# Split products for the folded output weights, and a scale vector made on VectorE instead of TensorE

## The chip, the cores and the metric

One core of one Trainium2 chip. The metric is the time of one launch on the device in microseconds (us). Each kernel is one program for five engines, each with its own instruction queue: TensorE (PE), VectorE (DVE), ScalarE (ACT), GpSimd (POOL) and SyncE (SP, which here only starts transfers). They meet through semaphores. Matmuls write to PSUM, which has eight banks of 128 x 512 fp32; everything else is in SBUF.

## The reference, cut to what matters

```python
mod = (silu(c) @ wmod).reshape(2, 6, 1, 512)
sa, ca, ga, sb, cb, gb = (mod[:, i] for i in range(6))
ga = sign(ga) * maximum(abs(ga), 0.25)          # the same for gb
h = layernorm(x) * (1 + ca) + sa                # x: 2 x 512 x 512, fp32
q = elu(h @ Wq.T + bq) + 1                      # 8 heads of 128 are used
out = (q @ M) / (q @ z + 1e-6)                  # per head; M: 8 x 128 x 128
x = x + ga * (repeat(out, 4) @ Wo.T)            # Wo: 512 x 4096
h = layernorm(x) * (1 + cb) + sb
x = x + gb * ffn(h)                             # base matmul, router softmax, rank-16 experts
```

ga and gb are the first and the second gate, sb and cb the second shift and the second scale.

## The kernel before, in words

Tokens are eight tiles of 128, four per batch. The program has a first part of 16 **units** (2 batches x 8 heads) and a second part of eight **steps** (one token tile each).

**Units.** Unit u computes the transposed queries of one head for a batch: `query` on PE (12 matmuls of 128 x 512, L1148), `exp_q` on ACT (relu and exp, L605 and L607), `sig_q` on DVE (L844). Values are split into a high fp32r part and a low remainder ("hi", "lo"), and a product is made of three fp32r matmuls (hi hi, hi lo, lo hi). Query heads are scaled (`q_norm`) and split by ACT (`q_hi`) with DVE (`q_lo`) for even heads and by POOL (`q_split`: L431, L433) for odd ones. POOL also splits the query weights (`wq_hi` L416, `wq_lo` L423).

**Output weights.** Four groups of Wo are summed in SBUF, in `wosum`, by accumulating transfers: two halves (4 heads each) of group 0 are loaded by SP's queue, and groups 1 to 3 are added by six transfers from POOL's queue (`wo_add`, L446), each of which waits for the one before it on its half. The last two are (3,0) and (3,1). `fold(h)` on PE then multiplies M of head h with wosum of head h as one fp32 matmul (L1199); ACT copies the high part (`mw_hi`, L633), DVE the low one (`mw_lo`, L883). Folds stand behind the queries of units 13 (heads 0, 1), 14 (2, 3) and 15 (4 to 7); fold(h) of h = 2 to 5 waits for mw_lo(h - 2), because it writes the same PSUM bank.

**Modulation.** The first gate's columns are made on DVE by multiply-and-sum passes over the transposed weights (`gate_part`, L837, units 4, 8 and 10), the second shift by POOL's products (`shift_product`, L466) and ACT's sums (`shift_add`). The second scale (item mod4) is four matmuls with 32 columns of silu(c) on PE in unit 14 (`mod_rows`, L1084), a copy on ACT, four transposes (`mod_transpose`, L1091) and a sum on DVE (`mod_finish`). The second gate (mod5) is made in the same way in step 0, and spread over partitions by two transfers (`gate_rows(1)`).

**Steps.** Step s projects tile s on PE (`project`, 24 matmuls, L1220, twice 12), DVE adds it to x (`attn_out`, L964, L966) and takes the statistics, POOL makes the reciprocal root and the shift (L389, L391, L396), ACT normalizes (`ln2_apply`, L580), PE transposes (`ln2_transpose`, L1127); ACT and DVE modulate and split. The feed-forward matmuls of tile s - 2 (L1236 to L1238) and the experts' of tile s - 3 (L1257) follow on PE. `ln2_transpose(0)` stands on PE behind the whole of `project(1)`, and `project(2)` behind it. On POOL, the splits of the feed-forward weights (L482 to L497) stand ahead of the statistics of step 0.

**Queues.** All orders are written by hand. The ring of three slots (`ITEMS`) carries the weights. SP waits for (2,0) before it loads mod4, and for (2,1) before fbias and mod5. On ACT a unit's own extra work stands ahead of its exp_q.

```python
def fold(h):
    if h % 4 == 0:
        pe.wait_ge(wo_in[G - 1][h // 4], 16)
    ...
    pe.matmul(ps_fold[h][:, :], mT[:, h, :], wosum[:, h, :], start=True,
              stop=True).then_inc(mw_done, 1)
```

Of the kernel before, what the change touches and what calls it, by code (L numbers as in the profile page):

```python
# [54 lines left out]
ITEMS = ["mod0", "mod1", "wq0", "wq1", "mod2", "mod3", "mod4", "mod5", "fw0", "fw1", "rb0", "rb1"]  # L55
LB_AT = 3 * HID
GROWS = (B + 1) * KC


def build(nc, x_d, c_d, wmod_d, wq_d, bq_d, z_d, wo_d, m_d, fw_d, lb_d, fb_d, map_d, out_d):  # L60
    with ExitStack() as ctx:
# [24 lines left out]
        ring = sb("ring", [P, RING, SLOT])  # L86
        mT = sb("mT", [P, HEADS, D])
        lb_hi = sb("lb_hi", [P, HID], F32R)
# [118 lines left out]
        srow_done, srow_ready, raw_ready = sem("srow_done"), sem("srow_ready"), sem("raw_ready")  # L207
        prod_ready, shift_sum = sem("prod_ready"), sem("shift_sum")
# [3 lines left out]
        full_dve = sem("full_dve")  # L212
        hn_ready, t_done, full_ready, hi_ready, lo_ready = sem("hn_ready"), sem("t_done"), sem("full_ready"), sem("hi_ready"), sem("lo_ready")
# [14 lines left out]
        wo_in = [[sem(f"wo_in{g}_{a}") for a in range(2)] for g in range(G)]  # L228
        mw_done, mwh_ready, mwl_ready = sem("mw_done"), sem("mwh_ready"), sem("mwl_ready")
# [29 lines left out]
        def _(sp):  # L259
            def released(name):  # L260
# [8 lines left out]
                elif name.startswith("mod"):  # L269
                    sp.wait_ge(mod_done, i - 3)  # L270
# [54 lines left out]
            for a in range(2):  # L325
                sp.dma_start(wosum[:, 4 * a:4 * a + 4, :], wo_d[0][:, a]).then_inc(wo_in[0][a], 16)
            load("mod3")
            sp.wait_ge(wo_in[2][0], 16)
            load("mod4")
            sp.wait_ge(wo_in[2][1], 16)  # L330
            sp.dma_start(fbias[:, :], fb_d.broadcast_to([P, FW])).then_inc(bias_in, 16)
            for name in ("mod5", "fw0", "fw1"):
                load(name)
            sp.dma_start(lb_raw, lb_d).then_inc(lb_in, 16)

            def gate_rows(g):
# [4 lines left out]
                sp.wait_ge(gate_out[g], 16)  # L341
                sp.dma_start(gate_rep[:, B * g:B * g + n // KC, :].rearrange("p b n -> p (b n)"),
# [27 lines left out]
        def _(pool):  # L370
# [27 lines left out]

            rstd(0, 0, 0, 2)
# [78 lines left out]
            for n in range(1, HEADS, 2):
                q_split(n)
# [51 lines left out]
        def _(act):  # L531
# [858 lines left out]
```

## Time and profile before

| | |
|---|---|
| median of 3 runs | 171.66 us (170.64 to 173.65) |
| the profiled execution, own time | 171.79 us |
| its span in the trace | 169.9 us |
| PE busy | 161.7 us, 95% of the span |
| DVE, POOL, ACT busy | 116.3, 97.7, 83.5 us |
| 16 DMA engines | about 1.0 busy from 25 us to 70 us, then mostly idle |

Times in the trace count from the start of the span. About 1.9 us of the execution's time lie outside of the span. Busy time of an engine says little alone: what matters is what PE waits for, and what stands between PE's waits. A record of a matmul is longer than what it costs in a row, since matmuls overlap; the chain's rows give the cost. An fp32 matmul has two records.

### The profile page before, as it was taken

The page shows a single profiled execution, that of the slowest core. Times are in us where ns is not written, and L with a number is a line of the kernel's source. Part 1 is how long each engine was busy: PE and PEld are TensorE (multiplying, and loading weights), DVE is VectorE, ACT ScalarE, POOL GpSimd, SP SyncE. Part 2 cuts the span into 40 slices and gives each one's busy share as a digit, 9 for nine tenths or more (in the row PEclk, how much of TensorE's full clock was granted, in tenths as well). Part 3 has the DMA queues.
Part 4 walks back from the last instruction along what each step waited for, and adds up shares of the span by engine and source line. Part 5 has one row for each costly group of instructions (what it writes and reads, how often), then busy time and mean ns, then how long its engine had stood idle before and what let it go on. Part 6 is the DMA issues. An engine that isn't in the chain of part 4 may idle for free.

```text
span 169.9 us, 2506 instructions
## 1 busy us (share of the span) xinstructions
PE 161.7 (95%) x848; PEld 126.7 (75%) x848; DVE 116.3 (68%) x272; ACT 83.5 (49%) x178; POOL 97.7 (58%) x123
## 2 busy tenths in 40 slices
PE   6999999899999988999999999999999999999992
PEld 2565588788577653565488898898988989889992
DVE  3756589965989875366125799677666677667763
ACT  3034574699868465358111881643542515437620
POOL 3677789799901393509952269999244292537000
PEclk9999999999999999999999999999999999999999
DMA  6999969899999999973001950000101010010105
GB/s 172 294 373 405 418 270 417 291 208 214 212 193 251 249 240 259 344 237 123 0 8 29 405 233 21 0 0 2 66 0 62 2 62 4 3 58 0 62 0 185
DMA packets 7811, 27.07 MB, mean 159 GB/s; under 512 B 1628, under 2 KB 1904, under 8 KB 5880
## 3 DMA queue, kind: packets, MB, share of 16 engines
q1 hardware_dynamic: 6648, 20.63, 32.5%
q0 software_dynamic: 864, 6.29, 18.5%
q8 instruction: 6, 0.10, 0.2%
q10 hardware_dynamic: 288, 0.01, 0.1%
q14 instruction: 5, 0.04, 0.1%
HBM read 24.78 MB, written 2.14 MB: 158 GB/s over the span
## 4 chain that ended last, share of the span: by engine, by line
PE 58%; DMA 28%; POOL 5%; SPq 3%; DVE 2%; issue 1%; DVEq 0%; ACT 0%
PE bank L1220 26%; DMA wosum<-wo_dram 14%; DMA ring<-wmod_dram 8%; DMA ring<-wq_dram 6%; PE bank L1236 5%; PE bank L1238 5%; PE bank L1237 5%; PE bank L1199 4%; PE bank L1148 3%; PE bank L1257 3%; PE bank L1127 2%; SPq L302 2%; POOL gate_rep L466 2%; POOL WQ L423 2%; POOL ring L466 1%
## 5 line engine op out<-in xcount | busy, mean ns | idle before, releaser
L1148 PE MATMUL bank<-HT,WQ 128*128 128x512 f32 x192 | 48.4, 400 | 0.8 <-ACT HT L562 0.7
L1148 PEld LDWEIGHTS bank<-HT,WQ 128*128 128x128 f32 x192 | 35.0, 188 | 12.1 <-issue 3.5
L562 ACT ACTIVATE bank<-bank,mods 128x128 f32<-128x128 f32 (+1 forms) x39 | 17.0, 485 | 20.8 <-PE bank L1127 19.5
L1220 PE MATMUL bank<-MW_hi,ql 128*128 128x512 f32 x64 | 25.0, 391 | 0.0
L1236 PE MATMUL bank<-WQ,HT 128*128 128x328 f32 x64 | 21.2, 331 | 0.0
L1238 PE MATMUL bank<-WQ,HT 128*128 128x328 f32 x64 | 20.0, 313 | 0.0
L605 ACT ACTIVATE et<-bank,bqs 128x512 f32<-128x512 f32 x16 | 11.0, 687 | 16.9 <-PE bank L1148 16.5
L844 DVE SCALAR_TENSOR_TENSOR sig<-bank,bqs,et 128x512 f32<-128x512 f32 x16 | 11.9, 747 | 10.4 <-ACT et L607 10.3
L964 DVE TENSOR_TENSOR et<-bank,gate_rep 128x512 f32<-128x512 f32 x8 | 5.5, 690 | 14.5 <-PE bank L1220 14.5
L389 POOL TENSOR_SCALAR rs<-mv 128x1 f32<-128x1 f32 (+2 forms) x11 | 2.6, 241 | 21.7 <-DVE mv L755 21.4
L1237 PE MATMUL bank<-HT 128*128 128x328 f32 x48 | 15.0, 312 | 0.0
L580 ACT ACTIVATE hn<-x_sb,rs 128x512 f32<-128x512 f32 x8 | 6.5, 815 | 16.0 <-POOL rs L396 16.0
L1220 PEld LDWEIGHTS bank<-MW_hi,ql 128*128 128x128 f32 x64 | 12.0, 188 | 2.6
L767 DVE TENSOR_TENSOR HT<-bank,HT 128x512 fp32r<-128x512 f32 x16 | 11.0, 685 | 3.5 <-ACT bank L562 1.7
L1220 PE MATMUL bank<-MW_hi,HT 128*128 128x512 f32 x32 | 12.9, 403 | 0.0
L1220 PE MATMUL bank<-MW_hi,WQ 128*128 128x512 f32 x32 | 12.6, 393 | 0.0
L1220 PE MATMUL bank<-MW_lo,HT 128*128 128x512 f32 x32 | 12.5, 391 | 0.0
L1220 PE MATMUL bank<-MW_lo,WQ 128*128 128x512 f32 x32 | 12.5, 390 | 0.0
L753 DVE BATCH_NORM_STATS2 stat<-x_sb 128x6 f32<-128x512 f32 x16 | 11.0, 687 | 2.1 <-DMA x_sb<-x_dram 1.8
L1236 PEld LDWEIGHTS bank<-WQ,HT 128*128 128x128 f32 x64 | 12.1, 188 | 0.1
L1238 PEld LDWEIGHTS bank<-WQ,HT 128*128 128x128 f32 x64 | 12.0, 188 | 0.0
L446 POOL DMA_DIRECT2D wosum<-wo_dram x6 | 5.8, 966 | 10.7 <-DMA wosum<-wo_dram 10.6
(158 smaller groups left out, 358.3 us busy)
## 6 DMA issues: line engine op xcount, KB each, us to landing
wosum<-wo_dram POOLq DMA_DIRECT2D x6, 1024.0 KB, 12.2
ring<-wmod_dram SPq DMA_DIRECT2D x4, 1024.0 KB, 12.8
x_sb<-x_dram SPq DMA_DIRECT2D x8, 256.0 KB, 7.5
ring<-wmod_dram SPq DMA_DIRECT2D x4, 512.0 KB, 8.7
wosum<-wo_dram SPq DMA_DIRECT2D x2, 1024.0 KB, 11.7
ring<-rscr SPq DMA_DIRECT2D x2, 1024.0 KB, 5.3
out_dram<-x_sb SPq DMA_DIRECT2D x7, 256.0 KB, 2.0
ring<-fw_dram SPq DMA_DIRECT2D x2, 655.0 KB, 9.8
```

The source lines that it names most:

```text
L562: return act.activation(dst, src, ACT.Identity, bias=shift, scale=scale)
L580: act.activation(ln_tile(TILES + t), x_sb[:, t, :], ACT.Identity, bias=rs[:, 1, 2, t:t + 1], scale=rs[:, 1, 1, t:t + 1]).then_inc(hn_ready, 1)
L605: act.activation(et[:, u % 2, :], q_bank(u)[:, :], ACT.Relu, bias=bqs[:, 2, h:h + 1], scale=-1.0).then_inc(neg_ready, 1)
L753: dve.bn_stats(stat[:, t, layer, :], x_sb[:, t, :]).then_inc(st_ready, 1)
L767: dve.tensor_tensor(dst[1], full, dst[0].bitcast(F32), ALU.subtract).then_inc(lo_ready, 1)
L844: dve.scalar_tensor_tensor(out=sig[b][:, h, :], in0=q_bank(u)[:, :], scalar=bqs[:, 1, h:h + 1], in1=et[:, u % 2, :], op0=ALU.add, op1=ALU. ...
L1148: ins = pe.matmul(q_bank(u)[:, :], WQ[:, w, h, k, :], HT[:, b, half, k, :], start=(half == 0 and k == 0 and w == 0), stop=(half == 1 and k ...
L1199: pe.matmul(ps_fold[h][:, :], mT[:, h, :], wosum[:, h, :], start=True, stop=True).then_inc(mw_done, 1)
L1220: ins = pe.matmul(o_bank(t)[:, :], lhs, MW[w][:, h, :], start=(h == 0 and a == 0 and w == 0), stop=(h == HEADS - 1 and a == 1))
L1236: pe.matmul(dst, h2[:, t % 2, 0, k, :], fhi[:, k, cols], start=False, stop=False, skip_group_check=True)
L1237: pe.matmul(dst, h2[:, t % 2, 0, k, :], flo(k)[:, cols], start=False, stop=False, skip_group_check=True)
L1238: ins = pe.matmul(dst, h2[:, t % 2, 1, k, :], fhi[:, k, cols], start=False, stop=(k == KC - 1), skip_group_check=True)
```

## The change

It edits six things.

1. **Fold.** M and wosum are split into high and low fp32r parts, and each fold is three fp32r matmuls. `wo_hi(h)` on ACT copies wosum's head h (units 12: heads 0, 1; 13: heads 2 to 4; 14: heads 5 to 7, each ahead of the unit's exp_q), `wo_lo(h)` on POOL subtracts. POOL splits M in two instructions of 128 x 1024. mT_hi lies in the memory of gate_rep, so `gate_rows(0)` waits for all folds.
2. **Second scale (mod4)** is made by eight `cb_part` passes of DVE (multiply and sum, as gate_part) behind the last mw_lo and in step 0; PE has no matmuls or transposes for it. Their second operand is silu(c) in PSUM, written by ACT (`silu_bank`). The later gate_parts also read it from PSUM.
3. **Second gate (mod5)** takes mod4's place in unit 14 and 15 on PE; its columns and its transpose (`gate_cols(1)`, `gate_transpose(1)`) come right behind the last mw_lo and in step 0.
4. **Loads.** Group 0 of Wo is loaded ahead of mod2, M and mod3; `wo_add(1, ...)` is issued between the query weight splits of heads 5 and 6; mod5 waits for (2,1), and fbias, fw0 and mod4 for (3,0).
5. **First layernorm** of tiles 6 and 7 is applied by ACT in unit 3 (DVE did it in unit 4), with a shift from POOL.
6. **Small ones.** `attn_out` writes its product back to the PSUM bank in place of et, so project(t) waits for x2_ready. silu rows are transposes in place of matmuls. q_norm of heads 14 and 15 comes later in step 2.

The diff, cut to its core:

```diff
+WO_STEPS = {12: (0, 1), 13: (2, 3, 4), 14: (5, 6, 7)}
-ITEMS = ["mod0", "mod1", "wq0", "wq1", "mod2", "mod3", "mod4", "mod5", "fw0", "fw1", "rb0", "rb1"]
+ITEMS = ["mod0", "mod1", "wq0", "wq1", "mod2", "mod3", "mod5", "mod4", "fw0", "fw1", "rb0", "rb1"]
...
             sp.dma_start(zin[:, :], z_d).then_inc(z_in, 16)
+            for a in range(2):
+                sp.dma_start(wosum[:, 4 * a:4 * a + 4, :], wo_d[0][:, a]).then_inc(wo_in[0][a], 16)
             load("mod2")
...
             load("mod3")
-            sp.wait_ge(wo_in[2][0], 16)
-            load("mod4")
             sp.wait_ge(wo_in[2][1], 16)
+            load("mod5")
+            sp.wait_ge(wo_in[3][0], 16)
             sp.dma_start(fbias[:, :], fb_d.broadcast_to([P, FW])).then_inc(bias_in, 16)
-            for name in ("mod5", "fw0", "fw1"):
+            for name in ("fw0", "mod4", "fw1"):
                 load(name)
...
+            def wo_lo(h):
+                pool.wait_ge(woh_ready, h + 1)
+                pool.tensor_tensor(MW[1][:, h, :], wosum[:, h, :], MW[0][:, h, :].bitcast(F32), ALU.subtract).then_inc(wol_ready, 1)
...
+            def wo_hi(h):
+                act.wait_ge(wo_in[G - 1][h // 4], 16)
+                act.activation(MW[0][:, h, :], wosum[:, h, :], ACT.Copy).then_inc(woh_ready, 1)
...
+            def cb_part(n):
+                b, k = divmod(n, KC)
+                if n == 0:
+                    landed(dve, "mod4")
+                    dve.wait_ge(psrow_ready, 2 * B)
+                if 1 <= n <= KC:
+                    dve.wait_ge(cb_ready, n)
+                dve.scalar_tensor_tensor(out=turned("mod4", k) if b else bank[3][:, :], in0=turned("mod4", k), scalar=1.0,
+                                         in1=ps_t[b][:, :], op0=ALU.mult, op1=ALU.mult,
+                                         accum_out=mods[:, 3, k, b:b + 1]).then_inc(cb_ready, 1)
...
             def fold(h):
-                if h % 4 == 0:
-                    pe.wait_ge(wo_in[G - 1][h // 4], 16)
+                pe.wait_ge(wol_ready, h + 1)
                 if h == 0:
-                    pe.wait_ge(m_in, 16)
+                    pe.wait_ge(raw_ready, KC * B)
+                    pe.wait_ge(ml_ready, 1)
                     pe.wait_ge(lo_ready, TILES)
...
-                pe.matmul(ps_fold[h][:, :], mT[:, h, :], wosum[:, h, :], start=True,
-                          stop=True).then_inc(mw_done, 1)
+                for i, (m, w) in enumerate(((mT_hi, 0), (mT_hi, 1), (mT_lo, 0))):
+                    ins = pe.matmul(ps_fold[h][:, :], m[:, h, :], MW[w][:, h, :], start=(i == 0), stop=(i == 2))
+                ins.then_inc(mw_done, 1)
...
                 if s == 0:
                     den(1, 1)
-                    mod_rows(5)
+                    gate_transpose(1)
```

POOL's queue from its last two accumulating transfers to the feed-forward weights, before (L446 is wo_add, L431 and L433 are q_split):

```order
L446 DMA wosum<-wo_dram 128x2048 x3
L431 TENSOR_SCALAR HT<-sig 128x512
L433 TENSOR_TENSOR ql_49<-sig,HT 128x512
L431 TENSOR_SCALAR HT<-sig 128x512
L433 TENSOR_TENSOR ql_49<-sig,HT 128x512
L431 TENSOR_SCALAR HT<-sig 128x512
L433 TENSOR_TENSOR ql_49<-sig,HT 128x512
L431 TENSOR_SCALAR HT<-sig 128x512
L433 TENSOR_TENSOR ql_49<-sig,HT 128x512
L482 MEMSET WQ 128x4
```

And the same place after the change (L467 is wo_lo, L512 and L514 split M):

```order
L472 DMA wosum<-wo_dram 128x2048 x2
L512 TENSOR_SCALAR mT_hi<-mT 128x1024
L514 TENSOR_TENSOR mT_lo<-mT,mT_hi 128x1024
L452 TENSOR_SCALAR HT<-sig 128x512
L454 TENSOR_TENSOR ql_49<-sig,HT 128x512
L467 TENSOR_TENSOR MW_lo<-wosum,MW_hi 128x512 x2
L452 TENSOR_SCALAR HT<-sig 128x512
L454 TENSOR_TENSOR ql_49<-sig,HT 128x512
L467 TENSOR_TENSOR MW_lo<-wosum,MW_hi 128x512 x6
L452 TENSOR_SCALAR HT<-sig 128x512
L454 TENSOR_TENSOR ql_49<-sig,HT 128x512
L452 TENSOR_SCALAR HT<-sig 128x512
```

Eight subtractions and the two instructions for M have come in between the last transfer and the last two q_splits.

ACT's queue from unit 13 on before (L605 and L607 are exp_q, L614 q_hi, L633 mw_hi, L542 the copy of mod4's rows):

```order
L605 ACTIVATE et<-bank,bqs 128x512
L607 ACTIVATE et<-et 128x512
L614 ACTIVATE HT<-sig 128x512
L633 ACTIVATE MW_hi<-bank 128x512 x2
L605 ACTIVATE et<-bank,bqs 128x512
L607 ACTIVATE et<-et 128x512
L614 ACTIVATE HT<-sig 128x512
L542 ACTIVATE mrow<-bank,msk 128x512
L633 ACTIVATE MW_hi<-bank 128x512 x2
```

And from unit 13 on after the change (L681 is wo_hi, L652 and L654 exp_q, L661 q_hi, L685 mw_hi, L584 the copy of mod5's rows):

```order
L681 ACTIVATE MW_hi<-wosum 128x512 x3
L652 ACTIVATE et<-bank,bqs 128x512
L654 ACTIVATE et<-et 128x512
L661 ACTIVATE HT<-sig 128x512
L685 ACTIVATE MW_hi<-bank 128x512 x2
L681 ACTIVATE MW_hi<-wosum 128x512 x3
L652 ACTIVATE et<-bank,bqs 128x512
L654 ACTIVATE et<-et 128x512
L661 ACTIVATE HT<-sig 128x512
L584 ACTIVATE mrow<-bank 128x512
L685 ACTIVATE MW_hi<-bank 128x512 x2
```

Of the eight copies of wosum two stand ahead of unit 12's exp_q, and three each ahead of those of units 13 and 14. In unit 14 three of them now lie between mw_hi and exp_q.

## Rows read from the trace of the kernel before

**Rows 1.** The page, busy time of each engine.

```profile
PE 161.7 (95%) x848; PEld 126.7 (75%) x848; DVE 116.3 (68%) x272; ACT 83.5 (49%) x178; POOL 97.7 (58%) x123
```

**Rows 2.** Waits of PE: total, times, longest.

```profile
PE bank L1199 <- DMA wosum<-wo_dram: 1.5, 1, 1.5
...
PE bank L1116 <- DVE sig L761: 0.6, 1, 0.6
```

**Rows 3.** The chain in order of time: start, us, what.

```profile
39.65 10.91 DMA wosum<-wo_dram
...
50.85 13.52 DMA wosum<-wo_dram
64.41 1.98 PE bank L1199 x4
...
76.48 3.43 PE bank L1199 x8
...
80.35 2.75 PE bank L1220 x12
83.10 1.00 PE bank L1162 x8
84.10 0.86 PE bank L1084 x8
...
93.98 0.44 PE bank L1127 x4
```

**Rows 4.** Windows: length, busy PE, PEld, DVE, ACT, POOL, clock, DMA share, GB/s.

```profile
20.00:25.00 5.00, 4.90 (x21) 3.73 (x21) 4.18 (x9) 3.26 (x6) 3.58 (x5) 1.00 0.75 299
25.00:30.00 5.00, 5.00 (x25) 4.09 (x24) 4.67 (x8) 2.23 (x4) 4.58 (x7) 1.00 0.97 403
30.00:35.00 5.00, 4.37 (x28) 3.64 (x27) 5.00 (x12) 3.61 (x6) 3.73 (x4) 1.00 0.92 270
35.00:40.00 5.00, 5.00 (x24) 4.14 (x23) 2.91 (x5) 4.72 (x8) 4.94 (x5) 1.00 1.03 213
...
60.00:65.00 5.00, 3.50 (x15) 2.42 (x14) 3.21 (x5) 3.41 (x6) 4.74 (x5) 1.00 1.02 248
```

**Rows 5.** Timeline of ACT in unit 13 and in step 0.

```profile
62.95 0.69 ACT L605 ACTIVATE et<-bank,bqs 128x512 f32<-128x512 f32 x1 [1.35 <-PE bank L1148]
...
64.21 0.61 ACT L614 ACTIVATE HT<-sig 128x512 fp32r<-128x512 f32 x1
...
91.80 0.81 ACT L580 ACTIVATE hn<-x_sb,rs 128x512 f32<-128x512 f32 x1 [6.17 <-POOL rs L396]
```

**Rows 6.** Timeline of DVE: at the start, and in unit 8.

```profile
9.68 0.55 DVE L761 TENSOR_SCALAR sig<-x_sb,mv,rs 128x512 f32<-128x512 f32 x1 [0.59 <-POOL rs L391]
...
42.89 3.22 DVE L837 SCALAR_TENSOR_TENSOR ring<-ring,gate_rep 128x512 f32<-128x512 f32 x1
...
46.04 0.69 DVE L837 SCALAR_TENSOR_TENSOR bank<-ring,gate_rep 128x512 f32<-128x512 f32 x1
```

**Rows 7.** Timeline of SP's queue where (2,1) has landed.

```profile
57.60 0.33 SPq L331 DMA_DIRECT2D fbias<-fb_dram  x1
```

**Rows 8.** Timeline of POOL: start, us, line, operation.

```profile
31.10 1.99 POOL L446 DMA_DIRECT2D wosum<-wo_dram  x2
...
61.06 0.62 POOL L431 TENSOR_SCALAR HT<-sig 128x512 fp32r<-128x512 f32 x1
61.76 1.30 POOL L433 TENSOR_TENSOR ql<-sig,HT 128x512 fp32r<-128x512 f32 x1
...
76.54 0.10 POOL L482 MEMSET WQ<- 128x4 f32 x1 [5.14 <-PE bank L1148]
...
86.16 1.30 POOL L497 TENSOR_TENSOR WQ<-ring,lb_hi 128x512 fp32r<-128x512 f32 x1
90.43 0.19 POOL L389 TENSOR_SCALAR rs<-mv 128x1 f32<-128x1 f32 x1 [2.98 <-DVE mv L755]
```

**Rows 9.** Tile wosum: its transfers, from issue to landing.

```profile
DMA to landing us min/median/max: 8.3/12.2/13.5
```

More of the change, by code:

```diff
@@ L268, in released @@
                     sp.wait_ge(shift_sum, KC * B)
-                elif name.startswith("mod"):
-                    sp.wait_ge(mod_done, i - 3)
+                elif name == "mod4":
+                    sp.wait_ge(cb_ready, KC * B)
+                elif name == "mod5":
+                    sp.wait_ge(mod_done, 1)
                 elif name.startswith("wq"):
@@ L648, in bias_init @@
                 elif t == TILES - 2:
-                    act.wait_ge(og_ready, TILES)
+                    act.wait_ge(x2_ready, TILES)
                 else:
@@ L681, in _ @@
                 if u == 15:
-                    mod_evac(4)
+                    mod_evac(5)
+                if u == 8:
+                    for b in range(B):
+                        silu_bank(b, False)
                 for n in SHIFT_PARTS.get(u, ()):
@@ L688, in _ @@
                     r_rows(0)
+                for h in WO_STEPS.get(u, ()):
+                    wo_hi(h)
                 if u == 12:
@@ L700, in _ @@
                 if s == 0:
+                    for b in range(B):
+                        silu_bank(b, True)
+                    gate_row(1)
                     den_rows(1)
-                    mod_evac(5)
-                if s == 1:
-                    gate_row(1)
                 if s in (2, 3):
@@ L925, in _ @@
                     gate_cols(0)
-                if u in (3, 4):
-                    apply(2 * u - 2)
-                    apply(2 * u - 1)
+                if u == 3:
+                    apply(4)
+                    apply(5)
                 if u == 8:
@@ L955, in _ @@
                 mw_lo(h)
-            mod_finish(3)
+            gate_cols(1)
+            for n in range(KC):
+                cb_part(n)
+            cb_finish(0)
+            for n in range(KC, KC + 2):
+                cb_part(n)
             def attn_out(t):
@@ L1020, in _ @@
                     recip_cols()
-                    gate_cols(1)
+                    for n in range(KC + 2, B * KC):
+                        cb_part(n)
+                    cb_finish(1)
                 if s == TILES - 1:
@@ L1027, in _ @@
                     ln2_lo(s - 1)
-                for n in {1: range(8, 12), 2: range(12, 16)}.get(s, ()):
+                for n in {1: range(8, 12), 2: range(12, 14)}.get(s, ()):
                     q_norm(n)
@@ L1103, in silu_row @@
                 for k in range(KC):
-                    ins = pe.matmul(ps_main[b][:, k * P:(k + 1) * P], sct[:, k, b:b + 1].broadcast_to([P, P]), ident[:, :],
-                                    start=True, stop=True, skip_group_check=True)
+                    ins = pe.transpose(ps_main[b][:, k * P:(k + 1) * P], sct[:, k, b:b + 1].broadcast_to([P, P]), ident[:, :])
                 ins.then_inc(srow_done, 1)
             def ln1_transpose(t):
-                pe.wait_ge(hn_ready, t + 1)
+                if t in ACT_LN1:
+                    pe.wait_ge(hn_act, ACT_LN1.index(t) + 1)
+                else:
+                    pe.wait_ge(hn_ready, t + 1 - sum(a < t for a in ACT_LN1))
                 if t >= TPB:
@@ L1209, in project @@
                     if t >= 2:
-                        pe.wait_ge(og_ready, t - 1)
+                        pe.wait_ge(x2_ready, t - 1)
                 if t == 0:
@@ L1294, in _ @@
                 if u == 14:
-                    mod_rows(4)
+                    mod_rows(5)
                 if u == 4:
@@ L1304, in _ @@
                 if u == 15:
[L1305 removed]
+                    mod_transpose(5)
                 if 10 <= u < 14:
@@ L1362 @@
     turned = arr("L0_wmod").reshape(HID, 6, KC, P).transpose(1, 3, 2, 0)
-    whole = [turned[2], turned[3], wmod[4], wmod[5]]
+    whole = [turned[2], turned[3], turned[4], wmod[5]]
     dram = {
```

112 lines of the change are left out of this document (74 added, 38 removed).

## The prediction

> **What bounds the kernel now.** I read the page's busy times first. PE is busy for 95% of the span [rows 1], so work taken from PE counts, and work that moves to DVE, ACT or POOL counts only where PE comes to wait for it. Then the waits of PE: from 20 us on there are two of size, 1.5 us in front of the first fold (L1199), for a transfer into wosum, and 0.6 us in front of a transpose of the first layernorm (L1116), for DVE [rows 2]. The chain confirms it: the accumulating transfers (2,0) and (3,0), 10.91 and 13.52 us, lead to the fold at 64.41, and from there PE alone carries the chain for 97 us [rows 3]. The windows say why the transfers are slow: from 25 us on the 16 DMA engines are full. Plain loads run at 403 GB/s (25 to 30 us), accumulating ones at 213 GB/s (35 to 40 us) with the same engines full [rows 4]. So a 1.05 MB half costs 4.9 us of all engines when accumulated, and 2.6 us when only loaded.
>
> The change must then be read in three places: what PE loses, when (3,0) and (3,1) land, and what ACT and POOL must do between these landings and PE's next need.
>
> **PE's sum.** A fold is 3.43 us / 4 = 0.86 us now [rows 3]. A 512-column fp32r matmul is 2.75 us / 12 = 0.23 us [rows 3], three are 0.69: 8 x 0.17 = 1.4 us less. The second set of `mod_rows` in step 0 goes (0.86 us), and its four transposes with it (0.44 us, as the four at 93.98) [rows 3]: 1.3 us. `gate_transpose` only moves. ACT's layernorm of tiles 6 and 7 can end the 0.6 us in front of L1116: ACT has two 0.81 us instructions more in unit 3 [rows 5], DVE two fewer; nearly all 0.6 counts. The wait of 1.5 us may go [rows 2]. Together 1.4 + 1.3 + 0.6 + 1.5 = 4.8 us is the most that PE can win.
>
> The silu rows as transposes save up to 0.9 us of PE before 9 us, but the transposes of tiles 2 and 3 wait behind DVE's apply that starts at 9.68 for POOL [rows 6], and this does not move: 0, with 0 to 0.9 as bounds. DVE's gate_part at 42.89 took 3.22 us beside POOL's products, against 0.69 us alone [rows 6]; with the operand in PSUM it should take 0.69. That frees 2.5 us of DVE in unit 8, where PE does not wait: 0 to 0.3.
>
> **When (3,0) lands, T30.** Now at 64.4 (PE starts then). The work of the DMA engines ahead of it changes so: mod4 (2.6 us) goes behind it and mod5 (2.6 us) comes ahead of it, which is even. fbias and the start of mod5, which SP issued from 57.60 on [rows 7], go behind it. In 60 to 65 us the engines moved 1.24 MB, where 1.07 would be accumulation alone (213 GB/s) [rows 4]; solving for the mix, 0.37 MB or 0.9 us was plain load, some 1.2 us from 57.6 to 64.4. And the first accumulations are issued some 3.5 us before the present 31.10 [rows 8], behind head 5's split. But that is into engines that are 0.97 and 0.92 busy [rows 4]: what it wins is the idle share, at most 0.15 + 0.4 us there, plus up to 1.25 us of the window 20 to 25 (0.75) if the new order of loads fills it. I take 1.5 us of these 1.8. T30 = 64.4 - 1.2 - 1.5 = **61.7**. (3,1) follows 4.9 us of engine work later, plus a share of fbias: T31 = T30 + 5.4 = 67.1; the transfers take up to 13.5 us when they share [rows 9].
>
> **POOL's chain from T30.** wo_hi(0), 0.6; eight wo_lo at 1.30, the form at 61.76 [rows 8], 10.4; the three q_splits behind wo_lo(0), 0.62 + 1.30 and their gap each [rows 8], 6.1; the feed-forward splits, 76.54 to 87.46, 10.9 [rows 8]; then the statistics of step 0, from 90.43 to ACT's start at 91.80 [rows 5, 8], 1.3, and ln2_apply(0) with its hand-over, 0.9 [rows 5]. Sum 30.2: `ln2_transpose(0)` can start at T30 + 30.2 = 91.9. Now POOL is through at 87.46 and idles for 2.98 us [rows 8], so this cover is used up.
>
> **ACT's chain from T31.** wo_hi(4) stands ahead of exp_q(13), and mw_hi(0), on which fold(2) waits, behind it. In order: wo_hi(4) 0.6, exp_q 1.26 (62.95 to 64.21) and q_hi 0.55 [rows 5], mw_hi twice 1.1, wo_hi three times 1.65, exp_q and q_hi 1.85, the copy of mod5's rows 0.55, mw_hi(2, 3) 1.15, mw_lo 0.7: 9.4, and then fold(4) can start. Four folds 2.8 and four transposes 0.44: project(0) at T31 + 12.7. Then project(0), 5.5, den 1.0, a transpose and turnarounds 0.25, project(1) 5.5 (four times the 12 matmuls in all) [rows 3]: `ln2_transpose(0)` at T31 + 25.0 = 92.1.
>
> Both chains give some 92.0. It now starts at 93.9 (the chain's 93.98, with a record before it) [rows 3], so the gain is **1.9 us**, and not 4.8. Behind this place nothing is added to a step that PE would feel: DVE's last two cb_parts (0.7 us each, with one operand in PSUM) [rows 6] lie in step 0, where DVE idles, and the later waits on x2_ready instead of og_ready come 0.7 us after an event that has 5 us to spare. gate_rows(0) waits for fold(7), some 79 us, and takes under 5 us of the 7 that are left. The gain then stays to the end: 171.66 - 1.9 = 169.76, say 169.7 us. The profiled execution (171.79) stands 0.13 above the median, which I leave out.
>
> A rule to weigh: DVE's q_lo has two SBUF inputs, and in units 13 to 15 it now meets runs of wo_lo. The row at 42.89 shows what such a run can do: 3.22 us in place of 0.69, until POOL's products ended [rows 6]. The Trainium skill (SBUF — State Buffer, Who interferes with whom) says that such an instruction and one of GpSimd that reads SBUF exclude one another for their whole length; the trace agrees with its 3.22 us. Applied to each q_lo beside a run of wo_lo, the rule gives rival C.
>
> **The rivals.**
>
> *A, PE's whole sum counts.* Then mod5, issued only once (2,1) has landed, stays behind (3,0), which lands 2.6 us earlier, T30 = 59.1. POOL's chain gives 89.3, ACT's 89.5 with T31 = 64.5: 4.4 to 4.6 us less, up to PE's 4.8. Time 167.0. For it: fbias, issued at the same place now, left few bytes ahead of (3,0). Against it: in 55 to 60 us the engines are full in any case. Chance 0.27.
>
> *B, my forecast*, one chain or the other binds at about 92. Chance 0.47.
>
> *C, DVE is held by POOL.* q_lo(2) waits until wo_lo(4) ends and q_lo(4) until wo_lo(7) ends, each up to 3.2 - 0.7 = 2.5 us [rows 6]. Then mw_lo(0), mw_lo(2) and fold(4) come up to 1.5 us later on ACT's chain, 93.6 in place of 92.1: 0.3 us gain, 171.4. Chance 0.13.
>
> *D, slower: ACT is parked.* If (3,1) lands where it can now, 57.9 + 13.5 = 71.4 [rows 7, 9], ACT stands at wo_hi(4) with exp_q(13) and mw_hi(0) behind it, and PE at fold(2). `ln2_transpose(0)` at 71.4 + 25.0 = 96.4: 2.5 us more, 174.2. It decides from T31 = 68.9 on; with C on top, 175.7. For it: T31 is only 1.8 us under that point, and fw0 and mod4 now load beside (3,1). Against it: (3,1) has less ahead of it than now. Chance 0.13.
>
> **How the numbers follow.** The time is B's, 169.7. B's own range is T30 within 1.5 us, 168.2 to 171.2. The range reaches to A's 167.0 with a little under it, and into D: 166.7 to 173.2. About 2% is what a measurement of this kernel can tell from no change, so the bounds are 168.2 and 175.1. Faster: A's 0.27 less its upper edge, and the lower edge of B: 0.28. Slower: only D with C on top: 0.06. Same: 0.66.
>
> **What would show it.** Right: the trace has T30 near 61.7 and T31 near 67 (start of the first and of the fifth wo_hi on ACT); ACT and POOL without idle time from there to 78 us; the folds 0.69 us each; POOL's feed-forward splits ending near 89 in place of 87.5; ln2_transpose(0) near 92, with a small wait of PE on ACT; each step behind it as long as now. Wrong: T30 at 59 with PE never waiting (A); a q_lo of over 2 us (C); an idle time of ACT of over 2 us in front of wo_hi(4) and of PE in front of fold(2) (D). A wait of PE in any of steps 2 to 7 that is not there now would show that the steps do feel the change, which my sum excludes.

## The result and the profile after

| | before | after |
|---|---|---|
| median | 171.15 us (170.36 to 173.65, 4 runs) | 172.53 us (172.24 to 174.08, 4 runs) |
| profiled execution, its span | 171.79, 169.9 us | 172.56, 170.8 us |
| PE busy | 161.7 us, 95% | 157.9 us, 92% |
| DVE, POOL, ACT busy | 116.3, 97.7, 83.5 us | 125.5, 111.5, 89.8 us |

The ratio after / before is 1.010, with a 95% interval of 1.005 to 1.016. The change makes the kernel about 1% slower, where 169.7 us (1% faster) was forecast. It is inside the 2% called "no change" ahead of time, but on the other side of zero. Ratios and their intervals compare the fast executions alone, the medians of the tables take in all of them, and of the traces only e1's is of a slow execution (176.19 us).

The page, busy time of each engine, answers to [rows 1]:

```profile
PE 157.9 (92%) x836; PEld 126.0 (74%) x836; DVE 125.5 (73%) x287; ACT 89.8 (53%) x191; POOL 111.5 (65%) x135
```

PE did lose 3.8 us of work. The waits of PE (who waits, for whom: total, times, longest) say where it went; they answer to [rows 2]:

```profile
PE bank L1214 <- ACT hn L627: 1.7, 1, 1.7
...
PE bank L1183 <- DVE gcol L894: 1.5, 1, 1.5
PE bank L1151 <- DMA ring<-wmod_dram: 1.4, 2, 1.1
PE bank L1183 <- DVE gcol L890: 1.0, 1, 1.0
PE bank L1345 <- DVE rrow L1079: 0.7, 1, 0.7
PE bank L1235 <- DVE sig L922: 0.5, 1, 0.5
```

The fold's 1.5 us and the first layernorm's 0.6 us of [rows 2] are gone. In their place stand `ln2_transpose(0)` (L1214) 1.7 us, the second gate's transpose (L1183, for L894) 1.5 us, the first gate's transpose (L1183, for L890) 1.0 us, and the experts' matmuls `lora(0)` (L1345) 0.7 us. The 1.4 us at L1151 lie ahead of 12 us: the silu rows are done sooner, and PE then waits for the first modulation weights. Set against the starts of the same PE work before:

| PE's work | before | after | difference |
|---|---|---|---|
| first matmul of project(0) | 80.10 | 77.78 | -2.32 |
| ln2_transpose(0) | 93.82 | 93.45 | -0.37 |
| lora(0) | 113.43 | 114.00 | +0.57 |
| ln2_transpose(7), the last | 156.02 | 156.67 | +0.65 |

So 2.3 us had been won when the steps began, 2.0 of them were lost in step 0, although its `mod_rows` and transposes (1.3 us) are gone, and another 0.9 by the experts' first matmul. The first difference is rough: e3, below, differs from the changed kernel only in step 2, and there project(0) starts at 76.87. The loss in step 0 is firm: from project(0) to `ln2_transpose(0)` it is 15.67 us here, 15.56 in e3 and 13.72 before. The chain of work in order of time (start, us, what) shows step 0 no longer carried by PE; it answers to [rows 3]:

```profile
78.49 0.68 DVE MW_lo L961
79.30 0.88 DVE gcol L888
80.20 1.22 DVE gcol L889
81.45 1.52 DVE gcol L890
83.09 0.75 DVE bank L870 x2
...
86.26 1.30 issue
87.56 1.29 DVE ring L870 x4
88.86 0.62 DVE bank L1047
...
91.24 0.36 DVE rcol L942
91.62 1.41 DMA rscr<-rcol
93.05 4.65 DMA ring<-rscr
97.72 3.59 DVE sig L952 x4
...
109.65 1.84 DVE sig L952 x2
...
114.00 1.02 PE bank L1345 x6
```

From 78.5 to 114.0 us the chain is DVE's queue and what it feeds: the gate's columns, six `cb_part` passes, `attn_out(0)` (L1047), the reciprocals of the denominators (L942), their way out to memory and back (rb0), and the q_norms (L952) that need them. In [rows 3] PE alone carried this stretch.

The DVE timeline of that stretch (start, us, engine, line, operation, out<-in) has the reason:

```profile
79.09 0.18 DVE L887 TENSOR_REDUCE gcol<-bank 128x8 f32<-128x32 f32 x1
79.30 0.87 DVE L888 TENSOR_SCALAR gcol<-gcol 128x8 f32<-128x8 f32 x1
80.20 1.21 DVE L889 SCALAR_TENSOR_TENSOR gcol<-gcol 128x8 f32<-128x8 f32 x1
81.45 1.51 DVE L890 SCALAR_TENSOR_TENSOR gcol<-gcol 128x8 f32<-128x8 f32 x1
82.99 0.18 DVE L894 RECIPROCAL gcol<-gcol 128x4 f32<-128x4 f32 x1
...
86.22 1.43 DVE L877 TENSOR_SCALAR mods<-mods 128x4 f32<-128x4 f32 x1
```

and POOL's timeline beside it:

```profile
78.84 2.56 POOL L531 TENSOR_SCALAR WQ<-ring 128x1310 fp32r<-128x1310 f32 x2
...
82.88 3.17 POOL L535 TENSOR_TENSOR HT<-ring,WQ 128x655 fp32r<-128x655 f32 x2
85.98 1.64 POOL L535 TENSOR_TENSOR WQ<-ring,WQ 128x655 fp32r<-128x655 f32 x1
...
88.30 1.30 POOL L540 TENSOR_TENSOR WQ<-ring,lb_hi 128x512 fp32r<-128x512 f32 x1
91.23 0.19 POOL L404 TENSOR_SCALAR rs<-mv 128x1 f32<-128x1 f32 x1 [1.63 <-DVE mv L820]
```

Three passes over eight columns take 0.87, 1.21 and 1.51 us, and `cb_finish` over four columns 1.43. Each ends as one of POOL's splits ends: L888 at 80.17, half way through the two L531; L889 at 81.41, with the second; L890 at 82.96, with the first L535, 82.9; L877 at 87.65, with the one from 85.98, 87.62. In the kernel before the same passes ran from 90.9 us, when POOL had long finished its splits, and took 0.17 us each (its DVE timeline):

```profile
90.88 0.17 DVE L813 TENSOR_SCALAR gcol<-gcol 128x8 f32<-128x8 f32 x1
...
91.28 0.17 DVE L815 SCALAR_TENSOR_TENSOR gcol<-gcol 128x8 f32<-128x8 f32 x1
```

POOL's one-column statistics ran beside them there (L391, 90.71 to 91.29) and held none; why they do not is not shown.

Last, ACT's timeline at the landings, beside the forecasts of 61.7 and 67.1:

```profile
58.96 1.16 ACT L681 ACTIVATE MW_hi<-wosum 128x512 fp32r<-128x512 f32 x2 [1.82 <-DMA wosum<-wo_dram]
...
66.06 0.63 ACT L681 ACTIVATE MW_hi<-wosum 128x512 fp32r<-128x512 f32 x1 [2.80 <-DMA wosum<-wo_dram]
```

### The profile page after: what moved, and what is told of

It reads as the page before. It is cut to its first block, busy times and chain, and to the rows that moved or that the text cites. A ratio compares the mean times of both kernels' runs of the same rounds, so it can differ in the third digit from the quotient of the medians.

```text
span 170.8 us, 2532 instructions
## 1 busy us (share of the span) xinstructions
PE 157.9 (92%) x836; PEld 126.0 (74%) x836; DVE 125.5 (73%) x287; ACT 89.8 (53%) x191; POOL 111.5 (65%) x135
## 4 chain that ended last, share of the span: by engine, by line
PE 52%; DVE 26%; DMA 8%; ACT 5%; issue 4%; SPq 1%; POOL 1%; DVEq 0%; ACTq 0%
PE bank L1235 17%; PE bank L1308 13%; DMA ring<-wmod_dram 5%; PE bank L1326 4%; PE bank L1324 4%; DVE sig L952 4%; PE bank L1325 4%; PE bank L1345 3%; DMA ring<-rscr 3%; DVE bank L870 2%; DVE sig L922 2%; PE bank L1287 2%; PE bank L1249 2%; ACT et L652 2%; DVE gcol L889 2%
## 5 line engine op out<-in xcount | busy, mean ns | idle before, releaser
L627 ACT ACTIVATE hn<-x_sb,rs 128x512 f32<-128x512 f32 x8 | 6.5, 812 | 16.5 <-POOL rs L411 16.5
L652 ACT ACTIVATE et<-bank,bqs 128x512 f32<-128x512 f32 x16 | 10.9, 684 | 7.1 <-PE bank L1235 6.7
L404 POOL TENSOR_SCALAR rs<-mv 128x1 f32<-128x1 f32 (+2 forms) x11 | 2.1, 191 | 19.0 <-DVE mv L820 18.7
L1308 PE MATMUL bank<-MW_hi,HT 128*128 128x512 f32 x32 | 12.7, 398 | 0.0
L467 POOL TENSOR_TENSOR MW_lo<-wosum,MW_hi 128x512 fp32r<-128x512 f32 x8 | 11.1, 1406 | 0.8 <-ACT MW_hi L681 0.8
L654 ACT ACTIVATE et<-et 128x512 f32<-128x512 f32 x16 | 10.1, 632 | 0.5
## 6 DMA issues: line engine op xcount, KB each, us to landing
wosum<-wo_dram SPq DMA_DIRECT2D x2, 1024.0 KB, 11.7
```

What stands on the lines that cost most here:

```text
L467: pool.tensor_tensor(MW[1][:, h, :], wosum[:, h, :], MW[0][:, h, :].bitcast(F32), ALU.subtract).then_inc(wol_ready, 1)
L652: act.activation(et[:, u % 2, :], q_bank(u)[:, :], ACT.Relu, bias=bqs[:, 2, h:h + 1], scale=-1.0).then_inc(neg_ready, 1)
L654: act.activation(et[:, u % 2, :], et[:, u % 2, :], ACT.Exp, scale=-1.0).then_inc(e_ready, 1)
L1308: ins = pe.matmul(o_bank(t)[:, :], lhs, MW[w][:, h, :], start=(h == 0 and a == 0 and w == 0), stop=(h == HEADS - 1 and a == 1))
```

## The experiments

The theory after the result, theory 1, has two parts. (a) DVE's short passes wait out POOL's splits, some 3 us in all around 79 to 83 us. (b) Behind them six `cb_part` passes (four of 0.8 us, two of 0.6) stand ahead of `attn_out(0)` and of the reciprocals on DVE's in-order queue, and PE feels both, at `ln2_transpose(0)` and, through rb0, at `lora(0)`. The first rival: one of PE's new waits is the loss, and goes when its cause goes. The second: POOL's 14 us more are, wherever they lie. Each run was timed in rounds with the kernel before (medians of before: 171.18 for e1 to e5, 171.60 for e6 to e9, 171.93 for e10 to e12), and each of these three sets ran on another chip. Across the sets ratios are compared, not medians.

| run | edit | median us | ratio to before (95%) |
|---|---|---|---|
| after | | 172.53 | 1.010 (1.005 to 1.016) |
| e1 | three cb_parts ahead of attn_out(0), not six | 173.44 | 1.011 (1.007 to 1.016) |
| e2 | gate_transpose(1) behind the whole of project(0) | 173.27 | 1.010 (1.001 to 1.020) |
| e3 | q_norm of heads 14, 15 where it was | 172.36 | 1.0045 (0.9995 to 1.0095) |
| e5 | second gate's raw columns in PSUM | 170.59 | 0.998 (0.994 to 1.002) |
| e6 | parts 2 and 3 undone | 169.46 | 0.988 (0.979 to 0.996) |
| e7 | e5, first gate's sign in PSUM | 169.57 | 0.987 (0.979 to 0.995) |
| e8 | e5, POOL's statistics ahead of its last splits | 169.23 | 0.986 (0.978 to 0.993) |
| e9 | e3, e5, e7 and e8 together | 168.93 | 0.982 (0.973 to 0.991) |
| e10 | e6 with the mends of e3, e7, e8 | 169.04 | 0.986 (0.978 to 0.995) |
| e11 | e6 with fp32 folds | 170.62 | 0.993 (0.989 to 0.997) |
| e12 | e9 with fp32 folds | 168.20 | 0.978 (0.974 to 0.983) |

### e1: attn_out(0) ahead of three passes

```diff
-            for n in range(KC):
-                cb_part(n)
-            cb_finish(0)
-            for n in range(KC, KC + 2):
+            for n in range(3):
                 cb_part(n)
...
                     recip_cols()
-                    for n in range(KC + 2, B * KC):
+                    cb_part(3)
+                    cb_finish(0)
+                    for n in range(KC, B * KC):
```

> Only three of VectorE's eight cb_parts stay ahead of attn_out(0), the other five come behind the reciprocal columns. Theory 1 (VectorE's in-order queue held attn_out(0), which started at 88.8 us with its tile ready near 86.1): attn_out(0) starts near 86.2, PE's wait of 1.69 us in front of ln2_transpose(0) shrinks to 0.2 to 0.4, and PE is 1.3 to 1.5 us earlier at that transpose. Rival (POOL's weight splits, which end at 89.6, bind ln2_transpose(0)): it stays later than 92.5 and at most 0.9 us is won there. On what is left at the end, two theories part: if each wait of PE counts by itself, the time falls by 1.3 to 1.5 us against the changed kernel; if VectorE's chain from the reciprocal columns over the load of rb0 to the query scaling and lora(0) binds in step 3, lora(0) stays within 0.5 us of 114.0, PE waits 1.5 to 2 us in front of it instead of 0.74, and the time falls by under 0.5 us.

PE's waits in e1:

```profile
PE bank L1344 <- DVE rrow L1076: 2.0, 1, 2.0
...
PE bank L1182 <- DVE gcol L894: 1.4, 1, 1.4
```

The wait at `ln2_transpose(0)` is gone, as it should be once `attn_out(0)` isn't late. But nothing is won (1.011): the wait at `lora(0)` grew from 0.7 to 2.0 us. In its trace DVE's gate columns begin 2.7 us later than in the changed kernel's (81.82 against 79.09), from work ahead of the edit, so only who waits for whom and distances are read from it, not starts. Counted from the second gate's transpose, `ln2_transpose(0)` comes 8.7 us behind it in place of 10.2, and `lora(0)` 30.7 in place of 30.8. Taking away one wait shows the next one; the first rival falls for this wait.

The edit has a price of its own, though. rb0 is loaded into mod4's place in the ring, which the last cb_part sets free, and the edit puts five of them behind the reciprocals. e1's chain:

```profile
93.81 2.43 DVE ring L870 x8
...
96.31 4.30 DMA ring<-rscr
```

rb0's load starts as the last pass ends (96.24), 3.4 us behind the reciprocals, where it was 1.5 us behind them in the changed kernel. So e1 shows that the way through rb0 binds `lora(0)`, and not what six passes ahead of `attn_out(0)` cost by themselves.

### e2: the gate's transpose later

```diff
                     den(1, 1)
-                    gate_transpose(1)
                 project(s, last[:2])
                 project(s, last[2:])
+                if s == 0:
+                    gate_transpose(1)
```

On ACT the copy of the denominators also moves ahead of the gate's row.

> gate_transpose(1) stands behind the whole of project(0) on PE, and ACT copies the denominators ahead of the gate row. The wait of 1.46 us in front of that transpose goes. Theory 1 (VectorE's queue is the bound in step 0): attn_out(0) starts where it did, near 88.8, the wait in front of ln2_transpose(0) grows from 1.69 to about 3.1 us, and the time stays within 0.3 us of the changed kernel. Rival (each wait of PE counts by itself): 1.4 us faster. The denominators leave about 1.5 us earlier, which only helps if the reciprocal columns were waiting for them; by theory 1 they wait for VectorE.

PE's waits in e2:

```profile
PE bank L1214 <- ACT hn L627: 2.9, 1, 2.9
```

The 1.5 us at the second gate's transpose are gone, and `ln2_transpose(0)` now waits 2.9 in place of 1.7. The ratio is that of the changed kernel. `attn_out(0)` starts at 88.34 us, nearly as late as before the edit (88.78). So PE's early start there was worth nothing: DVE decides when `ln2_transpose(0)` may start. The first rival falls for this wait as well.

### e3: q_norm of heads 14 and 15 back in its place

```diff
-                for n in {1: range(8, 12), 2: range(12, 14)}.get(s, ()):
+                for n in {1: range(8, 12), 2: range(12, 16)}.get(s, ()):
...
-                if s == 2:
-                    q_norm(14)
-                    q_norm(15)
```

> The scaling of query heads 14 and 15 goes back in step 2 to where it was, ahead of the routing of tile 0. Theory 1: it took 1.9 us of VectorE between the routing of tile 0 and attn_out(3), so hw_lo(0) moves ahead by what it frees; PE's wait of 0.74 us in front of lora(0) goes in whole or in part, 0.3 to 0.7 us faster. Rival (the late reciprocal columns and rb0's late landing alone make that wait, the place of the two scalings does not matter): no difference over 0.2 us, the wait stays at 0.7 us.

The wait at `lora(0)` falls from 0.74 to 0.32 us, the others stay (1.3 at the gate, 1.7 at `ln2_transpose(0)`). The ratio, 1.0045, is 0.6% under the changed kernel's, but the two intervals overlap (from 1.005 to 1.0095): a small gain that is likely, and not shown by itself.

### e5: one operand in PSUM

The second gate's raw columns, and their scaled values after them, are kept in eight columns of a PSUM bank instead of in SBUF. No instruction is removed.

```diff
                 raw, sign, lim = gcol[:, 0, :, :], gcol[:, 1, :, :], gcol[:, 0, :, :]
+                if g:
+                    dve.wait_ge(mwl_ready, HEADS)
+                    raw = lim = bank[4][:, 0:B * KC].rearrange("p (b k) -> p b k", b=B)
```

> In gate_cols(1) the raw values lie in PSUM instead of SBUF, so none of its operations reads two operands from SBUF. Theory of the lock (its 8-column operations took 0.87, 1.21 and 1.51 us in place of 0.17 because each waited for the end of a GpSimd instruction that reads SBUF): each takes 0.2 us or less, gate_cols(1) ends near 80.4 instead of 83.1, PE does not wait in front of gate_transpose(1), the cb_parts and attn_out(0) come up to 2.5 us earlier, both waits of PE (1.46 and 1.69 us) shrink, 1 to 2 us faster unless the chain to lora(0) binds. Rival (the operations were slow for another reason, such as the wait between dependent instructions): their durations stay near 1 us and nothing moves.

DVE's timeline in e5:

```profile
78.32 0.17 DVE L891 TENSOR_SCALAR gcol<-bank 128x8 f32<-128x8 f32 x1
78.52 0.17 DVE L892 SCALAR_TENSOR_TENSOR bank<-bank,gcol 128x8 f32<-128x8 f32 x1
78.73 0.17 DVE L893 SCALAR_TENSOR_TENSOR gcol<-bank,gcol 128x8 f32<-128x8 f32 x1
...
82.46 0.62 DVE L877 TENSOR_SCALAR mods<-mods 128x4 f32<-128x4 f32 x1
...
84.21 0.69 DVE L1050 TENSOR_TENSOR bank<-bank,gate_rep 128x512 f32<-128x512 f32 x1
```

The same three passes, all beside POOL's L531 (77.35 to 79.93), take 0.51 us instead of 3.59. `cb_finish(0)` (L877), which the edit leaves alone, is still held, 0.62 us. The wait at the gate's transpose is gone, `attn_out(0)` (L1050) starts at 84.21 instead of 88.78, and the wait at `lora(0)` with it. The ratio goes from 1.010 to 0.998, the intervals don't meet: 1.2%, some 2 us, by where eight columns lie. That is part (a), as far as it is the gate's passes, shown by removing it. Apart from the added wait, which is met by then, the PSUM operands are the only thing that differs. The Trainium skill (SBUF — State Buffer, Who interferes with whom) says so: a VectorE instruction with at most one SBUF input, outside its two-port modes, doesn't contend with GpSimd. It also counts the plain `tensor_scalar` among the operations that can enter such a mode; L888 and L877, with one SBUF input each, took 0.87 and 1.43 us beside POOL, which agrees.

What is left at `ln2_transpose(0)` in e5 has another cause. POOL's timeline:

```profile
86.88 1.29 POOL L540 TENSOR_TENSOR WQ<-ring,lb_hi 128x512 fp32r<-128x512 f32 x1
88.25 0.19 POOL L404 TENSOR_SCALAR rs<-mv 128x1 f32<-128x1 f32 x1
```

and PE's:

```profile
90.47 0.66 PE L1217 MATMUL bank<-ident,hn 128*128 128x128 f32 x4 [1.65 <-ACT hn L627]
```

DVE's statistics were there at 86.6, and POOL took them up only at 88.25, right behind its last split. This is the chain from T30 of the prediction: it was there all along, hidden by a later one on DVE.

### e6: second scale and second gate as before

Parts 2 and 3 are undone; the split folds, the order of loads (but for mod4 and mod5, which change places) and parts 5 and 6 stay.

```diff
+                    mod_rows(4)
...
-                    gate_transpose(1)
+                    mod_rows(5)
...
-                    for n in range(KC + 2, B * KC):
-                        cb_part(n)
-                    cb_finish(1)
+                    gate_cols(1)
```

> The changed kernel with its parts 2 and 3 undone: the second scale is again made on TensorE in unit 14, the second gate in step 0, and there are no cb_parts; split folds, loads and the rest stay changed. Theory 1 (parts 2 and 3 cost more on VectorE than they save on PE): PE has 1.3 us more work but no wait at a gate transpose in step 0; project(0) starts near 77.8 and project(1) near 85.8, attn_out(0) starts when its tile is ready, ln2_transpose(0) near 91.5 to 92 (POOL's splits end at 89.6 and bind it), 1.5 to 2.5 us faster than the changed kernel. Rival (the loss comes from parts 1 and 4, the split folds and the order of loads): it stays within 0.5 us of the changed kernel or gets slower by the 1.3 us of PE's work.

It has 1.0 us more of PE's work (158.9 busy) and a span 4.1 us shorter than the changed kernel (166.7). PE doesn't wait at `ln2_transpose(0)`, at the second gate's transpose, nor at `lora(0)` beyond 0.2 us. The ratio of 0.988 against 1.010 shows that parts 2 and 3 together cost about 2.2% (some 3.9 us; the two intervals don't meet), and that the rest of the change gains 1.2%. POOL is as busy as in the changed kernel (111.9 us), so its 14 us more are not the loss by themselves: the second rival falls.

### e7, e8, e9: the mends

e7 puts the first gate's sign into PSUM:

```diff
+                if g == 0:
+                    sign = ps_mod[:, 2 * P:2 * P + B * KC].rearrange("p (b k) -> p b k", b=B)
```

> As e5_gate_psum, and gate_cols(0) keeps its sign in PSUM too, so its 8-column operations do not read two operands from SBUF either, beside POOL's split of M. Theory of the lock: the operation that took 1.33 us takes 0.2, and PE's wait of 0.7 to 1.0 us in front of gate_transpose(0) goes. But ACT waits 1.8 us for (3,0) behind it, and POOL's chain starts from there, so by theory 1 with POOL as the next bound at most 0.3 us of it arrives at the end. Rival (waits of PE add up): 0.7 us faster than e5_gate_psum.

In the changed kernel the second of these passes took 1.33 us, beside POOL's split of M (1.34 us from 54.26); its DVE timeline:

```profile
54.30 1.33 DVE L889 SCALAR_TENSOR_TENSOR gcol<-gcol 128x8 f32<-128x8 f32 x1
```

DVE's timeline in e7:

```profile
53.79 0.16 DVE L894 SCALAR_TENSOR_TENSOR gcol<-gcol,bank 128x8 f32<-128x8 f32 x1
53.99 0.16 DVE L895 SCALAR_TENSOR_TENSOR gcol<-gcol,bank 128x8 f32<-128x8 f32 x1
```

The wait at the first gate's transpose (1.0 us in the changed kernel, 0.7 in e5) is gone. PE spends some of it at fold(2) and fold(4) (0.4 and 0.5 us), and 1.7 us at `ln2_transpose(0)` as in e5. The ratio is 1.1% under e5's, but the intervals just overlap.

e8 moves POOL's statistics of step 0 ahead of its last three splits:

```diff
             for k in range(KC):
+                if k == KC - 1:
+                    rstd(3, 1, 0, 1)
+                    shift(0)
```

> As e5_gate_psum, and POOL does the root and the shift of step 0 ahead of its last three splits (3.6 us of them), which nobody needs before the first feed-forward matmul near 98 us. Theory (POOL's queue is the next bound at ln2_transpose(0), as the prediction's chain had it): PE's wait of 1.65 us in front of it falls to 0.3 or less and ln2_transpose(0) starts near 89; 1.2 to 1.6 us faster than e5_gate_psum, about 169.2 us. Rival (the load of rb0, which waits for the reciprocal columns and the last cb_part, binds step 2 and 3 instead): PE waits in front of lora(0) or project(4) for what was won, under 0.5 us faster.

POOL's timeline in e8:

```profile
83.37 1.61 POOL L538 TENSOR_TENSOR HT<-ring,WQ 128x655 fp32r<-128x655 f32 x1
88.59 0.19 POOL L404 TENSOR_SCALAR rs<-mv 128x1 f32<-128x1 f32 x1 [3.60 <-DVE mv L824]
```

POOL now waits 3.6 us for DVE, and PE's wait at `ln2_transpose(0)` falls from 1.65 only to 1.02 us: DVE's queue binds again. One of its items is `cb_finish(0)`, which has no PSUM operand and took 1.60 us here beside that L538 (83.41 to 85.01), where 0.17 is its time alone.

What e7 and e8 each add to e5 is shown by their waits only. Their ratios are 1.1% and 1.2% under e5's, which was timed in another set, but their spans (167.8 and 167.9 us) are longer than e5's (166.8).

e9 has e7's and e8's edits on top of e5, and e3's order of q_norm.

> e5, e7 and e8 together, and the scaling of heads 14 and 15 back in its old place. If the theory is whole, PE has no wait above 0.4 us behind the first 10 us, and the time is the old sum: 4.8 us less PE work and waits than before, less what the folds wait for (3,0): about 168.5 us, 2.7 us under the kernel before. If rb0 binds, it stays above 169.5 us.

PE's waits in e9:

```profile
PE bank L1293 <- DVE MW_lo L970: 0.4, 1, 0.4
...
PE bank L1220 <- ACT hn L631: 0.2, 1, 0.2
```

`ln2_transpose(0)` starts at 89.25 us with a wait of 0.16, against 93.45 in the changed kernel and 93.82 before. The ratio is 0.982 (0.973 to 0.991): the change with its waits mended is faster than the kernel before. It is not mended whole: both cb_finish are still held, 1.21 and 1.28 us, and no run moves them to PSUM.

### e10, e11, e12: what each part is worth

e10 is e6 with e9's mends. e11 and e12 are e6 and e9 with the fp32 folds of before:

```diff
-                for i, (m, w) in enumerate(((mT_hi, 0), (mT_hi, 1), (mT_lo, 0))):
-                    ins = pe.matmul(ps_fold[h][:, :], m[:, h, :], MW[w][:, h, :], start=(i == 0), stop=(i == 2))
-                ins.then_inc(mw_done, 1)
+                pe.matmul(ps_fold[h][:, :], mT[:, h, :], wosum[:, h, :], start=True, stop=True).then_inc(mw_done, 1)
```

> The changed kernel with parts 2 and 3 undone (second scale by PE's matmuls, second gate in step 0, as before), and with the three mends that e9 has: the first gate's sign in PSUM, POOL's statistics of step 0 ahead of its last three feed-forward splits, and q_norm of heads 14 and 15 with 12 and 13. Theory 1 (the eight multiply-and-sum passes can only be worth PE's 1.3 us of mod_rows and transposes, and in e9, where PE waits 0.16 us at ln2_transpose(0), they are at last worth it): this run is 1.3 us over e9, that is about 170.2 with e9 at 168.9. Theory 2 (what the passes save on PE they give back elsewhere even when mended, by DVE's order around attn_out(0)): this run is level with e9 or below, 168.5 to 169.0, since e6 without mends is already at 169.5 and had 0.7 us of waits at the first gate's transpose to lose.

PE's timeline in e10, then in e9:

```profile
90.59 0.60 PE L1215 MATMUL bank<-ident,hn 128*128 128x128 f32 x4
```

```profile
89.25 0.66 PE L1220 MATMUL bank<-ident,hn 128*128 128x128 f32 x4 [0.16 <-ACT hn L631]
```

At this place e9 is 1.34 us ahead, which is the 1.3 us of PE's work that part 2 takes away. Of the spans 0.9 us are left (166.7 against 165.8), and of the ratios (0.986 against 0.982) nothing that their intervals can tell. The medians went by theory 2, the trace half by theory 1: once mended, parts 2 and 3 are worth between nothing and 1 us, which these runs can't tell apart.

> e6 (second scale on PE again) with part 1 undone too: folds as one fp32 matmul, no wo_hi, no wo_lo, no split of M. Left of the change are the order of loads, the first layernorm on ACT, and the small ones. Theory 1 (PE is the bound, so the split folds are worth what they take from PE, 8 x 0.17 = 1.4 us): 169.5 + 1.4 = 170.9. Rival (the splits load POOL by 13 us and ACT by 4.6 us and give the gain back through POOL's feed-forward splits): no change to e6, 169.5 or under. A third answer, a fold that again waits for (3,0) on PE, would show as a wait at fold(0) and up to 1.5 us more, 172.4.

PE's timeline in e11 at its first folds:

```profile
59.74 2.91 PE L1224 MATMUL bank<-HT,WQ 128*128 128x512 f32 x12
62.49 1.02 PE L1276 MATMUL bank<-wosum,mT 128*128 128x512 f32 x2
```

The fold follows its query at once: the wait of 1.5 us in [rows 2] is gone with the fp32 folds too, so it was the order of loads that removed it. With parts 4 to 6 alone the ratio is 0.993 (0.989 to 0.997), 1.2 us. The split folds bring `ln2_transpose(0)` from 91.81 to 90.56, 1.25 us, and the span from 168.4 to 166.7: theory 1's 1.4 us, nearly, although the ratios' intervals (e6's is wide) overlap.

> e9 (all mends, scale on DVE) with part 1 undone. It asks the same of the split folds where DVE and POOL are fuller. Theory 1 (PE's 1.4 us count in full): 168.9 + 1.4 = 170.3. Rival (POOL, 13 us lighter, lets the statistics of step 0 and DVE's short passes through earlier, and this pays for the slower folds): 168.9 or less.

On e9's version the splits still bring `ln2_transpose(0)` forward (90.09 in e12, 89.25 in e9: 0.84 us) and the spans of the profiled runs say 0.6 us (166.4, 165.8), but the medians say the reverse: 0.978 for e12 against 0.982 for e9, with intervals that overlap widely. Whether some 14 us of POOL's work and 4 us of ACT's are worth spending for the split folds there stays open. These two have the lowest ratios of all versions.

## Why the prediction was wrong, point by point

- **PE's sum: right in its terms, but not whole.** A fold is three matmuls, 0.69 us in all, and e11 against e6 gives 1.25 us for the eight where 1.4 was said; e10 against e9 gives 1.3 for the mod_rows and transposes, as said. The folds' wait and the 0.6 us for the first layernorm went, though that layernorm's place kept 0.5 us of wait at a query one unit on. The silu rows bring PE's first query from 12.94 to 12.36 us, inside the bounds of 0 to 0.9. The sum lacks the 1.0 us that PE now waits for the first gate's columns.
- **T30 and T31: 2.7 and 1.0 us too late.** (3,0) landed by 58.96, not 61.7, and (3,1) by 66.06, not 67.1. The sum holds up to (2,1): 57.6 less mod4's 2.6 and the 1.5 of the earlier start is 53.5, and SP issued mod5 behind (2,1) at 53.39. From there (3,0) took 5.6 us where the sum has 8.2, with the whole of mod5 ahead of it. mod5 landed at 64.6, behind (3,0), as rival A argued, whose T30 was 59.1. But from 56 to 59 us the engines moved 341 GB/s where accumulation alone moves 213, so part of mod5 did go ahead, some 0.8 MB as an estimate solved in the prediction's way. A's number is then partly luck, and why (3,0) came so early stays open.
- **ACT's chain: 1.0 us too long.** project(0) started at T31 + 11.7, where 12.7 was said.
- **POOL's chain: right in its end, by two errors.** It was to be through with the splits 28.0 us behind T30, and took 30.6: 60.00 to 78.70 us for work put at 16.5, because the wo_lo took 11.1 us (said 10.4), the three q_splits 6.9 (said 6.1), and POOL stood 0.84 us for a wo_hi on ACT. With T30 2.7 us early the end came at 89.6, near the 89 foreseen. e5, where nothing else is late, shows this chain: `ln2_transpose(0)` at T30 (57.55) + 32.9.
- **The failed step: "Behind this place nothing is added to a step that PE would feel".** It costed the passes of step 0 at nothing since "DVE idles" there, and so the sum for `ln2_transpose(0)` took the later of two chains, ACT's and POOL's, and had none for DVE. DVE has idle time in step 0, but ahead of `attn_out(0)` its queue was filled: gate columns, six cb_parts and a cb_finish, from 79.09 to 88.78, with `attn_out(0)`'s bank ready at about 86.1. That makes it 2.7 us late; before it was DVE that waited for PE there, 6.6 us. POOL, done at 89.6, waits 1.6 us for DVE, and `ln2_transpose(0)` starts at 93.45 in place of 92. Behind this place another 0.9 us is lost where the sum has nothing: the reciprocals start at 91.24 instead of 90.44, DVE waits 0.75 us for rb0 before the q_norms, and `lora(0)` is late 23 us on. I counted only the "last two" cb_parts and left out what stood behind the six on an in-order queue. e5 and e6 show the first loss and its price by removing it; that the second comes through rb0 is read from the chain, with e1 and e3 for it.
- **The rule was weighed at the wrong place.** Rival C had the right mechanism, DVE held by POOL, and applied it to q_lo, where it came out at 1.79 us at most. The second gate's passes, moved from behind POOL's splits (0.17 us each, 90.88 to 91.45) to beside them, were not costed at all, and "`gate_transpose` only moves" took their place. Held, they cost DVE 3.1 us (3.59 less 0.51), the cb_finish behind them up to 1.3, and the first gate's pass 1.2, since POOL's new split of M lies beside it. Of these the prediction had none.
- **Rival D** did not happen: (3,1) came 5 us ahead of D's 71.4. The slower side had a chance of 0.06 for over 2%, and no case of mine lay between no change and 174; the mechanism that gave +1% wasn't among the rivals.
- **The test named for it worked.** "A wait of PE in any of steps 2 to 7 that is not there now": `lora(0)`, 0.74 us.
- **Small rows.** gate_part in unit 8 took 0.69 us each, as said; no wait of PE was there to be won by it.

## What to carry to other kernels

When an instruction moves on VectorE, ask what GpSimd does at its new place, even where it covers eight columns: a short instruction is held for as long as a long one. One operand in PSUM freed it here, and cost nothing that the traces show. When passes are put into an engine's "idle" time, look at what stands behind them on its queue, since idle time of a stage may lie wholly behind the instruction that others wait for. And when a wait on PE goes, list the chains that end just behind it (here DVE's at 91.1, POOL's at 89.6): a mend is worth only the distance to the next one, as e1, e2 and e8 show.

## What the runs showed of the hardware

- A VectorE pass over 128 x 8 or 128 x 4 elements that takes 0.17 us alone took 0.47 to 1.60 us beside GpSimd's splits (0.47 in e2, 1.60 in e8), and ended as the GpSimd instruction ended. Three in a row were held three times, once by each of three GpSimd instructions. With one operand in PSUM none was held (e5, e7: 0.16 and 0.17 us).
- `tensor_scalar` with a single SBUF input is held too (0.87 and 1.43 us), while the reciprocal (0.18) and the multiply-and-sum passes with silu(c) in PSUM (0.69) were never held beside the same splits.
- GpSimd is held in turn: its subtractions of 128 x 512, 1.30 us, took 1.75 us (63.68) and 1.84 us (74.95) where VectorE's q_lo of 0.68 us had started just before or with them, at 63.59 and 74.95.
